# Causal masks of the expert stage as TensorE matmuls, half-array matmuls first in every second unit, and a new order of the units

**Trace summary.** The page is one execution under the profiler, slowest core; times in us unless marked ns, Lnnn a source line. Parts: engine busy times, 40 slices in busy tenths (PEclk is TensorE's granted clock), DMA queues, the critical chain, the costliest instruction groups (busy, mean ns, idle before and its releaser), DMA issues.

```text
span 707.0 us, 11107 instructions
## 1 busy us (share of the span) xinstructions
PE 649.9 (92%) x4152; PEld 388.0 (55%) x4152; DVE 484.5 (69%) x1047; ACT 306.9 (43%) x443; POOL 185.7 (26%) x335
## 2 busy tenths in 40 slices
PE   6899897898999999999999999999999978997897
PEld 3457473344455467466565455765563434674575
DVE  1986658749888668788467975894595197833842
ACT  2432310671473553633635852335516746356142
POOL 4025420230035424411204222432104402241110
PEclk8999997998999999999999999999999989999899
DMA  7300182127220000280240000205610200000002
GB/s 215 85 0 1 35 226 69 35 66 197 68 68 2 0 1 3 63 197 8 71 128 1 2 1 0 67 2 133 179 52 2 66 2 2 3 2 0 2 2 66
DMA packets 30588, 37.52 MB, mean 53 GB/s; under 512 B 5223, under 2 KB 30003, under 8 KB 30408
## 3 DMA queue, kind: packets, MB, share of 16 engines
q1 hardware_dynamic: 29989, 36.46, 20.1%
q10 hardware_dynamic: 547, 0.37, 0.2%
HBM read 20.48 MB, written 16.34 MB: 52 GB/s over the span
## 4 chain that ended last, share of the span: by engine, by line
PE 63%; DVE 19%; ACT 9%; issue 3%; POOL 2%; DMA 1%; SPq 0%; ACTq 0%; POOLq 0%; DVEq 0%
PE acc L771 13%; PE ps L682 10%; PE ps L702 6%; PE ps L738 5%; DVE m L1236 5%; PE ps L758 5%; PE ps L715 4%; PE ps L706 3%; PE ps L719 2%; PE ps L779 2%; PE ps L693 2%; DVE m L1232 2%; PE ps L755 2%; PE ps L730 2%; PE ps L756 2%
## 5 line engine op out<-in xcount | busy, mean ns | idle before, releaser
L1434 POOL TENSOR_SCALAR_AFFINE_SELECT pt<-pt 125x500 f32<-125x500 f32 (+1 forms) x144 | 76.0, 530 | 349.2 <-ACT pt L973 268.5
L973 ACT ACTIVATE pt<-ps 125x750 f32<-125x750 f32 (+4 forms) x168 | 104.7, 656 | 116.6 <-PE ps L756 66.8
L738 PE MATMUL ps<-ks,qs 96*128 96x500 bf16 (+3 forms) x384 | 90.9, 325 | 11.3 <-DVE m L1236 6.2
L682 PE MATMUL ps<-cv,W 128*128 128x375 f32 x288 | 93.5, 480 | 3.1 <-DVE cv L1160 1.9
L1232 DVE TENSOR_REDUCE m<-ps 125x1 f32<-125x625 f32 (+1 forms) x96 | 79.0, 863 | 9.1 <-PE ps L740 8.4
L758 PE MATMUL ps<-qs,ks 98*128 98x250 bf16 (+3 forms) x384 | 76.2, 306 | 6.8 <-DVE m L1236 1.7
L1236 DVE TENSOR_REDUCE m<-ps 125x4 f32<-125x500 f32 (+2 forms) x72 | 70.1, 1017 | 9.6 <-PE ps L740 9.4
L977 ACT ACTIVATE pt<-ps 125x1000 f32<-125x1000 f32 (+1 forms) x72 | 59.5, 863 | 37.6 <-PE ps L758 36.7
L682 PEld LDWEIGHTS ps<-cv,W 128*128 128x128 f32 x288 | 53.6, 189 | 38.7 <-ACT xe L926 1.8
L771 PE MATMUL acc<-pt,vaug 125*32 125x250 f32 (+3 forms) x960 | 66.7, 393 | 3.9 <-POOL pt L1434 3.8
L771 PE MATMUL acc<-pt,v 125*65 125x250 f32 (+3 forms) x240 | 65.3, 388 | 2.3 <-POOL pt L1434 2.1
(11 more groups left out here) (191 smaller groups left out, 1056.4 us busy)
## 6 DMA issues: line engine op xcount, KB each, us to landing
stackd<-parts SPq DMA_DIRECT2D x16, 281.2 KB, 3.8
qs<-stackd SPq DMA_DIRECT2D x8, 562.5 KB, 4.9
ks<-stackd SPq DMA_DIRECT2D x8, 562.5 KB, 6.5
stackd<-parts SPq DMA_DIRECT2D x8, 421.9 KB, 3.5
stackd<-parts SPq DMA_DIRECT2D x16, 140.6 KB, 3.8
qs<-stackd SPq DMA_DIRECT2D x8, 281.2 KB, 3.6
ks<-stackd SPq DMA_DIRECT2D x8, 281.2 KB, 5.0
xin<-x_dram SPq DMA_DIRECT2D x3, 504.0 KB
```

The source lines that it names most:

```text
L682: mm = nc.tensor.matmul(d[0:m, C1 + s:C1 + s + HALF], w[k], src[k][:, s:s + HALF], start=(k == 0), stop=(k == n - 1))
L738: nc.tensor.matmul(d[0:WL, c + s:c + e], qs[0:STACK, SLOT[g], h + k, P * i:P * i + WL], ks[0:STACK, SLOT[g], h + k, s:e], start=True, stop ...
L973: ins = nc.scalar.activation(pt[:, i % 2, h, a0:T], ring(b, key)[0:P, c:c + T - a0], ACT.Exp, scale=HD ** -0.5 if st == "F" else DH ** -0.5)
L1434: nc.gpsimd.affine_select(out=diag, in_=diag, compare_op=ALU.is_ge, fill=0.0, base=0, pattern=[[0, diag.shape[1]], [1, P]], channel_multip ...
```

**Old kernel.**

- time, median of 3 runs: 707.86 us (707.82 to 708.55)
- the profiled execution, its own time: 708.98 us
- its span: 707.0 us
- mean granted TensorE clock: 0.972
- instructions: 11107

**Reference program.**

```python
# 1. token mixer: 192 -> 384, 4-tap depthwise convolution, gates, 384 -> 192, normalised
h = silu(conv(x @ W_in.T) + conv_b)
y = (silu(h @ W_x.T) * silu(h @ W_z.T)) @ W_out.T
h = gamma * (y - mean(y)) / (std(y) + 1e-6) + beta            # 749 tokens are left
# 2. causal attention of 12 heads of 16 channels
h = h + attn(layernorm(h))
# 3. three "experts" of 64 channels, each a causal attention of one head
gate = softmax(relu(x @ Wg1 + bg1) @ Wg2 + bg2)               # top 2 of 3, renormalised
for e in range(3):                 # e = 0: q goes through a 3-tap convolution first
    att = (q_e @ k_e.T) / sqrt(64)
    att = where(key > query, -inf, att)
    y_e = softmax(att) @ v_e
h = h + concat(w_e * y_e) @ Wp + bp
```

**Change tried.** For the experts alone, the mask on GpSimd is dropped. The last score matmul of the first piece no longer ends its sum, and a further bf16 matmul of the identity with a constant triangle of -1e30 (`mask_k`) is added to the diagonal block in PSUM; `pv` then waits for the exponential itself. The attention stage keeps its mask on GpSimd. In the linears with 192 inputs, the units whose index is odd run their two half-array matmuls first and their two whole-array matmuls second. The list `ORDER` is written anew for all lanes.

```diff
--- before.py
+++ after.py
@@ -224,21 +224,21 @@
 
 
 ORDER = merged("""
-m19 n5 m2 n m4 n6 m n6 m3 n6 m n m4 n m14 n2 m7 n2 m8 n m7 b m3 n m4 n m3 n9 s14 t s4 t e s e s e s e s e2 s e s
-e s3 v e s e v e t e v e v e v t e v n5 e n e v n4 e5 v e n3 e v e2 n2 m v2 e2 l n7 m n4 v2 m2 v m n2 s14 n t m2
...
+m8 n3 m15 n2 m2 n10 m2 n6 m2 n4 m4 n m16 n2 m6 n3 m14 n2 m7 n3 m n7 m3 n3 s14 t s2 b s2 t m e s e s e s2 e s e
+s3 e v e2 s e2 s v e t e v e v e t v e v e2 n9 v e3 n e2 v e2 v e2 n v2 e2 l n6 m n8 m2 s5 n3 m2 n s4 v s5 v2 t
...
 """)
 
 
@@ -374,7 +374,7 @@
 CONSTS = (-0.5, 0.5, -1.0, D / (D - 1.0), 1e-6, 1e-5)
 W_IN = 16 * (4 + 1)
 W_ALL = 16 * (2 + 2 * NQ + 4 * 4 + 4)
-N_CONSTS, N_MADE = 6, 3 + len(CONSTS)
+N_CONSTS, N_MADE = 7, 4 + len(CONSTS)
 N_ZEROED, N_ZEROED_F = 5, 4
 NPAIR = NT // 2
 SPACE_BYTES = 4 * (MI * (T + TAPS - 1) + MI * T + 4 * T) + 64
@@ -404,6 +404,7 @@
         idf = sb("idf", [128, 128])
         idb = sb("idb", [128, 128], BF16)
         mask_q = sb("mask_q", [P, P + 1], BF16)
+        mask_k = sb("mask_k", [P, P + 1], BF16)
         expo = sb("expo", [P, len(CONSTS), NT])
 
         xin = sb("xin", [P, NT, D])
@@ -510,7 +511,7 @@
         rl_a = tally("rl_a", NG)
 
         pv_done = {"A": tally("pv_done_A", NG * NT), "F": tally("pv_done_F", E * NT)}
-        causal = {"A": tally("causal_A", NG * NT), "F": tally("causal_F", E * NT)}
+        causal = tally("causal", NG * NT)
         y_out = {"A": tally("y_out_A", NG), "F": tally("y_out_F", E)}
 
         h1b_ok = tally("h1b_ok", 1)
@@ -694,31 +695,44 @@
                                               start=(k == 0), stop=(k == n - 1))
                 return mm
 
+            def halves(key, whole, half):
+
+                first = key[2] % 2
+                for n in range(2):
+                    (half if first else whole)(n, True)
+                for n in range(2):
+                    mm = (whole if first else half)(n, False)
+                return mm
+
             def features_of(b, key, o, src):
 
                 d = ring(b, key)
-                for n in range(2):
+
+                def whole(n, first):
                     c = C1 + HALF * n
-                    nc.tensor.matmul(d[:, c:c + HALF], W[:, 0, o:o + KA], src[:, HALF * n:HALF * (n + 1)],
-                                     start=True, stop=False)
-                for n in range(2):
+                    return nc.tensor.matmul(d[:, c:c + HALF], W[:, 0, o:o + KA], src[:, HALF * n:HALF * (n + 1)],
+                                            start=first, stop=not first)
+
+                def half(n, first):
                     c = C1 + HALF * n
-                    mm = nc.tensor.matmul(d[:, c:c + HALF], W[KB * n:KB * (n + 1), 1, o:o + KA],
-                                          src[KB * n:KB * (n + 1), T:T + HALF], start=False, stop=True)
-                return mm
+                    return nc.tensor.matmul(d[:, c:c + HALF], W[KB * n:KB * (n + 1), 1, o:o + KA],
+                                            src[KB * n:KB * (n + 1), T:T + HALF], start=first, stop=not first)
+                return halves(key, whole, half)
 
             def tokens_of(b, key, src, o, width):
 
                 d = ring(b, key)
-                for n in range(2):
+
+                def whole(n, first):
                     i = key[2] + NT // 2 * n
-                    nc.tensor.matmul(d[0:P, 512 * n:512 * n + width], src[:, P * i:P * (i + 1)], W[:, 0, o:o + width],
-                                     start=True, stop=False)
-                for n in range(2):
+                    return nc.tensor.matmul(d[0:P, 512 * n:512 * n + width], src[:, P * i:P * (i + 1)],
+                                            W[:, 0, o:o + width], start=first, stop=not first)
+
+                def half(n, first):
                     c = T + P * key[2]
-                    mm = nc.tensor.matmul(d[0:P, 512 * n:512 * n + width], src[KB * n:KB * (n + 1), c:c + P],
-                                          W[KB * n:KB * (n + 1), 1, o:o + width], start=False, stop=True)
-                return mm
+                    return nc.tensor.matmul(d[0:P, 512 * n:512 * n + width], src[KB * n:KB * (n + 1), c:c + P],
+                                            W[KB * n:KB * (n + 1), 1, o:o + width], start=first, stop=not first)
+                return halves(key, whole, half)
 
             def maxima_scores(key, d):
                 st, _, g, i, h = key
@@ -753,7 +767,11 @@
                         dst = d[0:WL, c + s:c + e]
                         if st == "F":
                             nc.tensor.matmul(dst, ka[:, g, P * i:P * i + WL], qa[:, g, s:e], start=True, stop=False)
-                            mm = nc.tensor.matmul(dst, kb[:, g, P * i:P * i + WL], qb[:, g, s:e], start=False, stop=True)
+                            mm = nc.tensor.matmul(dst, kb[:, g, P * i:P * i + WL], qb[:, g, s:e], start=False,
+                                                  stop=s != a0)
+                            if s == a0:
+                                mm = nc.tensor.matmul(d[0:WL, c + a0:c + P * (i + 1)], idb[0:P, 0:WL],
+                                                      mask_k[:, 1 - (P * i - a0):P + 1], start=False, stop=True)
                         else:
                             mm = nc.tensor.matmul(d[0:WL, c + s:c + e], ks[:, SLOT[g], h + k, P * i:P * i + WL],
                                                   qs[:, SLOT[g], h + k, s:e], start=True, stop=True)
@@ -859,7 +877,10 @@
                                 pe.wait_ge(*emptied_at(b, M_END))
                             if st == "F" and n == 0:
                                 pe.wait_ge(*emptied_at(b, VG_END))
-                        pe.wait_ge(*causal[st].at(b, n * NT + key[3] + 1))
+                        if st == "A":
+                            pe.wait_ge(*causal.at(b, n * NT + key[3] + 1))
+                        else:
+                            pe.wait_ge(*emptied_at(b, last_of_tile((st, "s2", n, key[3]))))
                         times_values(b, st, n, key[3]).then_inc(pv_done[st].sem, 1)
                     elif what == "yt":
                         pe.wait_ge(*y_out[st].at(b, n + 1))
@@ -1426,14 +1447,14 @@
                         pool.wait_ge(*var[v].at(b, 2 * n + 1))
                         nc.gpsimd.tensor_tensor(rs[:, q, own], va[:, q, own], expo[:, 0, own], ALU.pow
                                                 ).then_inc(var[v].of(b), 1)
-                    elif what == "s2" and key == last_of_tile(key):
+                    elif st == "A" and what == "s2" and key == last_of_tile(key):
 
                         i = key[3]
                         pool.wait_ge(*emptied_at(b, key))
-                        diag = pt[:, i % 2, 0:HG if st == "A" else 1, P * i:P * (i + 1)]
+                        diag = pt[:, i % 2, :, P * i:P * (i + 1)]
                         nc.gpsimd.affine_select(out=diag, in_=diag, compare_op=ALU.is_ge, fill=0.0, base=0,
-                                                pattern=[[0, diag.shape[1]], [1, P]], channel_multiplier=-1
-                                                ).then_inc(causal[st].sem, 1)
+                                                pattern=[[0, HG], [1, P]], channel_multiplier=-1
+                                                ).then_inc(causal.sem, 1)
                     elif what == "bo":
                         pool.wait_ge(*normed[2].at(b, NPAIR))
                         for n in range(0, NT, 2):
@@ -1461,13 +1482,14 @@
             nc.gpsimd.memset(idf[:, :], 0.0).then_inc(made, 1)
             pool.wait_ge(made, 1)
             select(idf[:, :], 0, -1, 1, 1.0, ALU.not_equal)
-            for t in (idb, mask_q):
+            for t in (idb, mask_q, mask_k):
                 nc.gpsimd.memset(t[:, :], 0.0).then_inc(made, 1)
             for n, v in enumerate(CONSTS):
                 nc.gpsimd.memset(expo[:, n, :], v).then_inc(made, 1)
             pool.wait_ge(made, N_MADE)
             select(idb[:, :], 0, -1, 1, 1.0, ALU.not_equal)
             select(mask_q[:, :], 0, -1, 1, NEG)
+            select(mask_k[:, :], -1, 1, -1, NEG)
             pool.wait_ge(consts, N_CONSTS - 3)
             nc.gpsimd.memset(qs[:, :, :, T:TP], 0.0).then_inc(consts, 1)
             nc.gpsimd.memset(ks[0:STACK, :, :, T:TP], 0.0).then_inc(consts, 1)
```

More of the change, by code:

```diff
@@ L226 @@
 ORDER = merged("""
-m19 n5 m2 n m4 n6 m n6 m3 n6 m n m4 n m14 n2 m7 n2 m8 n m7 b m3 n m4 n m3 n9 s14 t s4 t e s e s e s e s e2 s e s
-e s3 v e s e v e t e v e v e v t e v n5 e n e v n4 e5 v e n3 e v e2 n2 m v2 e2 l n7 m n4 v2 m2 v m n2 s14 n t m2
-t n3 m n2 m s3 e s2 e s e s2 e s e s3 e m v e2 s e s e m v e t e m t m3 v e v e m3 v e2 n e v m n e n v e n e m3
-v2 e s2 v f2 e s2 v f3 v2 f e f2 e s v e2 f b m s m f3 m s2 m s f4 s f s m2 f2 s2 f5 m2 f m s f6 m2 f2 s5 f2 s2
-m2 f s t s3 f v s e m4 v e t m2 v m2 t e s4 v e2 m2 v e2 m3 e3 m3 v e2 m3 s v e m e v t2 f e t m2 f3 v e l m2 v2
@@ new lines @@
```

(14 more changed lines are left out.)

**Forecast.** The prediction took TensorE, busy 649.9 of 707.0 us, to bound the kernel. Mask slots +5, waits ended -4, passages -4 and new order -1 summed to -4 us, so 704.0 us, range 697.5 to 710.5.

**Outcome.** Slower: a run takes 0.74% more time than it did.

| | before | changed |
|---|---|---|
| median | 710.55 us (13 runs, 705.01 to 716.22) | 714.16 us (13 runs, 710.98 to 720.35) |
| ratio | | 1.0074, 95% interval 1.0049 to 1.0098 |
| profiled execution, its time and span | 708.98 us, 707.0 us | 713.97 us, 712.2 us |
| its mean granted TensorE clock | 0.972 | 0.958 |

The kernel got slower by 0.74%, about 5.3 us. The forecast was 4 us faster. The median before is a little over that of the first three runs, since ten more runs stand in it; the two medians lie 3.6 us apart and don't give the ratio, which is formed from the fast runs alone.

A forecast was written before the change was run, and what follows sets the result against it.

The forecast's parts named there:

- the one on the new order: Whole list of units: new order may shorten the 4.8 us wait before the last batch's experts, or make new ones; 1 us gain.
- The masks' slots: Experts' scores on TensorE: 72 added mask matmuls at 0.05 to 0.1 us each cost 4 to 7 us, say 5.
- The waits that masks end: Experts: dropping 72 GpSimd selects ends about half of TensorE's 5.9 us mask waits and shortens steps at the end; 4 us gain.
- The passages between half and whole array: Linears: of at most 56 passages to the half array and back, some 40 disappear at 0.1 us each; 4 us gain.
- The way to the other side: Masks cost 0.15 us each, float32 weight loads unhidden, 11 us; passages bring only 2; near 712 us. Slower by over 0.2%: 0.22.

**Why the prediction was wrong.**

The main cause of the measured 0.74% (5.3 us) is the rewritten list of units, in the part up to the end of the first batch's attention, where it makes TensorE wait for about 3 us more. With the old list put back and all the rest of the change kept, the kernel took 1.0018 of the time before; with only that first part of the list put back it took 1.0002; with only that part new it took 1.0133. Traces show the distance to the kernel with the old first part at 3.8 us by 279 us of the span, 2.8 of them idle time of TensorE, and at 4.5 us at the end.

**The step that failed** is the one on the new order. The forecast said that it might shorten the one wait of 4.8 us before the last batch's experts, or make new ones, and counted a gain of 1 us. The order cost 0.56%, 4 us. The wait of 4.8 us did become 4.5 us, and the new waits outweighed it. Until the third attention result TensorE idles 27.5 to 29.5 us in the three traces with the new first part and 23.3 to 25.1 us in the five with the old one. The largest of the new waits is one of 2.15 us for GpSimd's product before the mixer's output projection, where the old list has 0.53. The new list had not been set against the old one unit by unit; its term was a guess.

**The second miss is as large.** Masks and half-array matmuls together were to bring 3 us (5 of slots, less 4 of waits, less 4 of passages). In the old order they brought none: 1.0018, 1.3 us slower, and not told from no change. The next three terms say why.

**The masks' slots: right.** The forecast had 72 of them at 4 to 7 us, say 5; whole experts compared in the traces before and after give 0.063 us for one, 4.5 us in all. The kernel with the masks alone gives 0.05 us in the same way.

**The waits that masks end: half the size.** The forecast was 4 us, as about half of the 5.9 us that TensorE waited for all masks was put down to experts, and more was hoped for where score, exponential and product follow one another. In the trace before, the experts have three of the 13 waits, 2.1 us, and with the masks alone moved to TensorE just these went, from 5.9 to 3.8 us, and the kernel got 0.46% slower. From 664 to 695 us, in the last batch's experts, TensorE's waits in the trace before hold none for GpSimd, since each product stands a unit behind its mask in the list.

**The passages between half and whole array: wrong in number, and not seen in the time.** A passage is one way from whole-array matmuls to half-array ones and back. The forecast priced it at 0.13 us, took at most 56 to disappear in 28 groups of three units, and counted 40 at 0.1 us, 4 us. But in a group only the first two units can join their half-array matmuls, so that 28 was the bound; they meet 22 times in the new order and 15 in the old one. Where it happens, a meeting is worth 0.2 to 0.4 us (4.26 us for two neighbours instead of 4.48, 3.16 for three instead of 3.55). The Trainium skill, in "TensorEngine Tiling (Array Packing)", Key Properties, says that changing the tiling mode drains TensorE; the trace agrees as to the excess around the half-array matmuls. Yet the half-array matmuls first alone gave 1.0019 (0.9999 to 1.0040), and in stretches at the full clock that hold five meetings the kernel with them took 313.7 us, the kernel before 313.6. What takes the gain back is open; there it is not the clock.

**The clock was left out of the sum.** It was 0.974 in the 29 executions of the kernel before beside the experiments, and 0.962 after. Within the 13 executions of the changed kernel the span falls by 4.6 us for each 0.01 of clock (0.955 goes with 718.6 us, 0.969 with 709.2); within the other kernels the slope is 1.2 to 5.2 us. So the clock is worth several us here. But it isn't the whole cause: the kernel with the old first part of the list had 0.967 and lost nothing against before, while that with the new first part had 0.968 and lost 1.3%. At the same clock of 0.93 up to the third attention result, the new list reaches it 3.4 us later than the old one, with 3.2 us more idle time. Between the changed kernel and that with the old first part the clock differs by 0.0045, by these slopes 0.5 to 2.3 us of the 5.1 us between them. Withheld clock also isn't time lost as such: between the 15th and the 18th of the 24 attention and expert results these two kernels run the same list, the clock is 0.93 and 0.98, and the stretch takes 94.7 and 93.9 us, as the slower TensorE waits less. The Trainium skill, in "TensorE: Matmul & The Clock Gate", Part 1, has TensorE's clock pass either half or all of its pulses depending on how busy the array has been. The traces agree as to the two levels. That the new order as such brings longer stretches at half clock is not shown: between 110 and 135 us the clock was 0.59 in the changed kernel and 0.80 before, but 0.66 with masks and half-array matmuls first in the old order.

**The way to the other side** was to be masks of 0.15 us each and passages that bring 2 us, near 712 us. The outcome was of about that size, but not by that way: the masks cost 0.063 us.

Left open: what part of the order's loss a higher clock would give back, and why the clock is lower with masks on TensorE even in the old order (0.967 against 0.974). A kernel that holds the clock and leaves the order alone was not tried, nor was one that moves only the units behind the new waits.

**What to carry to other kernels.**

Where every engine walks one fixed list, a rewritten list is a change of its own, and here the one that cost most: put the old one back first when a bundle disappoints, and then splice old and new at a milestone to find where it loses. A spliced list can lose at its seam too: the new first part cost 0.7% before the new rest and 1.15% before the old one. How much a list costs depends on the rest of the kernel: this new one took 2.6% more time than the old with the masks still on GpSimd, and 0.56% with them on TensorE and half-array matmuls first. Moving work to the engine that is busy 92% of the time pays only if the waits that it ends, and not the busy time of the engine relieved, are larger than its slots: here 2.1 us against 4.5.

**What the runs showed of the hardware.**

- Executions of one and the same kernel differ by about 9 us (709.2 to 718.6 us of span for the changed one), and much of that goes with the mean granted clock of the execution (0.969 to 0.955, correlation -0.82 over 13; within the other kernels -0.32 to -0.94). A mean clock over a dozen executions tells more than one trace.
- In the same stretch of the same list, after nearly the same waits (0.61, 0.61 and 2.15 us before), the half clock held for different times: for 10 us before and with the masks alone, 14 us with the half-array matmuls first alone and in the kernel with the old first part, 17 us with both in the old order. With the new list it was 14 to 21 us. A mask matmul of 125 columns shows which level holds: 0.31 us at a granted clock of 0.50, 0.22 us at 1.00. Timeline of PE, kernel before, then masks and half-array matmuls first in the old order, each with the last mask at the half clock and the first at the full one:

```profile
121.28 0.31 PE L740 MATMUL ps<-mask_q,idb 125*128 125x125 bf16 x1
...
121.69 0.22 PE L740 MATMUL ps<-mask_q,idb 125*128 125x125 bf16 x1
```

```profile
132.95 0.31 PE L754 MATMUL ps<-mask_q,idb 125*128 125x125 bf16 x1
...
133.91 0.22 PE L754 MATMUL ps<-mask_q,idb 125*128 125x125 bf16 x1
```

- A lower clock costs less where TensorE also waits: 5 us of full-speed time withheld between the 15th and the 18th result (0.93 against 0.98 over 94 us) cost 0.8 us in these two executions.
- A bf16 matmul of 125 columns whose record shows 0.23 us takes only 0.04 to 0.06 us of the stream when it stands between float32 ones: the length of its record is not its cost.
